# Two passes of an expert layer as one pipeline, with fewer weight slots and a shorter normalisation in the graph stage

## The diff under test

The passes are one stream of units: at its seam the next units' rows are requested as soon as the rows that they need have landed, which GpSimd counts, and no engine empties its pipeline. The ring of weights has two slots instead of four, a layer is loaded by itself, and the biases of each unit are loaded by a transfer of their own. In the graph stage one statistics instruction takes two rows of 128 (interleaved), the square root has one step of third order and one of second in place of three of second, the scale factors are ready before the last gated sum, the row slots are placed at the start of a turn instead of its middle, ranks are multiplied at the end of TensorE's turn for a chunk younger by one, and normalised chunks are handed on in halves.

```diff
--- before.py
+++ after.py
...
-    WR, GR, AHEAD = 4, 16, 4
+    WR, BR, GR, AHEAD = 2, 4, 16, 4
...
                                  rows[bass.ds(at, TILE)].rearrange("(p j) k -> p (j k)", j=BLK)).then_inc(s_got[g], 16)
 
-            def weights_in(t, both):
-                held, new = sp.snap(both & 8, min_val=0, max_val=8), sp.snap(both & 7, min_val=0, max_val=E - 1)
-                w = t.slot(WR)
-                sp.to_reg(new)
-                with sp.If_ne(sp.to_reg(held), 8):
-                    wait_turn(sp, s_y, 1, t, 1 - WR)
-                    sp.dma_start(wt[:, w, :].bitcast(F32), w_dram[bass.ds(new, 1)].rearrange("a p h -> (a p) h")).then_inc(s_wt[w], 16)
-                with sp.Else():
-                    wait_turn(sp, s_y, 1, t, 1 - WR)
-                    sp.sem_inc(s_wt[w], 16)
...
+            def layer_in(t, code_, layer):
+
+                if t.real:
+                    held, new = sp.snap(code_ & 8, min_val=0, max_val=8), sp.snap(code_ & 7, min_val=0, max_val=E - 1)
+                    k = t.slot(WR)
+                    dst, sems = ((w1_t, s_w1), (w2_t, s_w2))[layer]
+                    sp.to_reg(new)
+                    with sp.If_ne(sp.to_reg(held), 8):
+
+                        if layer == 0:
+                            wait_turn(sp, s_mm1, 2, t, 2 - 2 * WR)
+                        else:
+                            wait_turn(sp, s_mm2, 1, t, 1 - WR)
+                        sp.dma_start(dst[:, k].bitcast(F32).rearrange("p k h -> p (k h)"),
+                                     w_dram[bass.ds(new, 1), layer].rearrange("a p h -> (a p) h")).then_inc(sems[k], 16)
+                    with sp.Else():
+
+                        wait_slot(sp, sems, 16, t, 0)
+                        sp.sem_inc(sems[k], 16)
+
+            def biases_in(t, code_):
+                if t.real:
+                    new = sp.snap(code_ & 7, min_val=0, max_val=E - 1)
+                    k = t.slot(BR)
+                    wait_turn(sp, s_y, 1, t, 1 - BR)
+                    sp.dma_start(b_t[:, k], b_dram[bass.ds(new, 1)].rearrange("a p k -> (a p) k")).then_inc(s_bt[k], 16)
+
+            def step(t, now, then, rows_too=True):
+                layer_in(t.on(1), then, 0)
+                biases_in(t.on(1), then)
+                layer_in(t, now, 1)
+                if rows_too:
+                    rows_in(t.on(AHEAD), now)
...
+            def second_pass(until):
...
+                for k in range(AHEAD):
+                    sp.wait_ge(s_landed, needs[k])
+                    rows_in(unit_at(NU + k), early[k])
+                now = codes(NU, until - NU + 1)
+                for k in range(until - NU):
+                    step(unit_at(NU + k), now[k], now[k + 1], rows_too=False)
+                    if k + AHEAD < EARLY:
+                        sp.wait_ge(s_landed, needs[k + AHEAD])
+                    else:
+                        sp.wait_ge(s_landed, NU + 1)
+                    rows_in(unit_at(NU + k + AHEAD), now[k])
...
-                    for i in range(GR):
-                        sp.wait_ge(s_out[i], 16 * BLK * ((NU + GR - 1 - i) // GR))
...
-            begin(NU, NU + WR)
-            written_out(NU + WR, LOAD_SPANS[1][0] * UT)
+            second_pass(LOAD_SPANS[1][0] * UT)
...
+            def landed(t):
+                g = t.slot(GR)
+                wait_apart(pool, s_const, s_out[g], 16 * BLK,
+                           Turn(t.group, (t.step - g) // GR, t.unroll // GR, UNITS // GR), 16 * BLK)
+                pool.sem_inc(s_landed, 1)
...
-                    last.then_inc(s_h, 1)
+                        if b % 4 == 3:
+                            last.then_inc(s_h, 1)
...
+                if pl.real:
...
+                    wait_turn(dve, s_rank, 1, pl, 1)
+                    wait_turn(dve, s_rw, 1, pl, 1)
+                    own(dve.tensor_tensor(ranked[:], ps_rank, hot[:, :, 1:G + 1], ALU.mult))
...
+                    with nc.allow_low_precision(reason="whole numbers, one of them not zero"):
+                        own(dve.tensor_reduce(slot_low[:, pl.slot(4), :], by_pass[:, 0], AX_X, ALU.add))
+                        dve.tensor_reduce(row_i[:, pl.slot(4), :, NEXT_AT], by_pass[:, 1], AX_X, ALU.add).then_inc(s_slot, 1)
...
-                    for b in range(G):
-                        own(dve.bn_stats(stats[:, 0, b, :], xs[:, one.slot(4), b, :]))
+                    for b in range(0, G, 2):
+                        own(dve.bn_stats(stats[:, 0, b:b + 2, :].rearrange("p g k -> p (g k)"),
+                                         xs[:, one.slot(4), b:b + 2, :].rearrange("p g d -> p d g")))
...
+                var, a, c, w, y = (ln_tmp[:, i] for i in range(5))
+                mean, squares = stats[:, :, :, 1], stats[:, :, :, 2]
...
+                    own(dve.tensor_scalar(var, squares, 1.0 / D, EPS, ALU.mult, ALU.add))
...
+                    own(dve.tensor_scalar(ln_bits[:, 0], var.bitcast(I32), 1, None, ALU.logical_shift_right))
...
+                    own(dve.tensor_scalar(ln_bits[:, 1], ln_bits[:, 0], -1.0, RSQRT_SEED, ALU.mult, ALU.add))
...
+                    own(dve.tensor_tensor(a, now, now, ALU.mult))
...
+                    own(dve.tensor_tensor(w, a, var, ALU.mult))
...
+                    own(dve.scalar_tensor_tensor(out=c, in0=w, scalar=-10.0 / 3.0, in1=w, op0=ALU.add, op1=ALU.mult))
...
+                    own(dve.scalar_tensor_tensor(out=y, in0=c, scalar=5.0, in1=now, op0=ALU.add, op1=ALU.mult))
...
+                    own(dve.tensor_tensor(a, y, y, ALU.mult))
...
+                    own(dve.scalar_tensor_tensor(out=c, in0=a, scalar=-0.5 * 0.375 ** 3, in1=var, op0=ALU.mult, op1=ALU.mult))
...
+                    if one.real:
+                        wait_turn(dve, s_h, 2, one, 0)
+                    else:
+                        dve.wait_ge(s_h, 2 * CHUNKS)
+                    wait_turn(dve, s_h2, 2, two, 0)
+                    own(dve.scalar_tensor_tensor(out=rstd[:], in0=c, scalar=1.5 * 0.375, in1=y, op0=ALU.add, op1=ALU.mult))
                 times_out(7)
                 add_loop(6)
                 own.sync()
                 if norms:
-                    own(dve.scalar_tensor_tensor(out=c, in0=a, scalar=-0.5, in1=var, op0=ALU.mult, op1=ALU.mult))
+                    dve.scalar_tensor_tensor(out=shift[:], in0=mean, scalar=-1.0, in1=rstd[:],
+                                             op0=ALU.mult, op1=ALU.mult).then_inc(s_norms, 1)
                 add_loop(7)
...
-                    own(dve.scalar_tensor_tensor(out=dd, in0=c, scalar=1.5, in1=y, op0=ALU.add, op1=ALU.mult))
-                own.sync()
-                if norms:
-                    own(dve.tensor_tensor(a, dd, dd, ALU.mult))
-                own.sync()
-                if norms:
-                    own(dve.scalar_tensor_tensor(out=c, in0=a, scalar=-0.5, in1=var, op0=ALU.mult, op1=ALU.mult))
-                own.sync()
-                if norms:
-                    if one.real:
-                        wait_turn(dve, s_h, 1, one, 0)
-                    else:
-                        dve.wait_ge(s_h, CHUNKS)
-                    wait_turn(dve, s_h2, 1, two, 0)
-                    own(dve.scalar_tensor_tensor(out=rstd[:], in0=c, scalar=1.5, in1=dd, op0=ALU.add, op1=ALU.mult))
-                own.sync()
+
+                    wait_turn(dve, s_norms, 1, t, 1)
                 if mid.real:
                     wait_turn(dve, s_tout, 2, mid, 2)
-                if norms:
-                    dve.scalar_tensor_tensor(out=shift[:], in0=msum, scalar=-0.5, in1=rstd[:],
-                                             op0=ALU.mult, op1=ALU.mult).then_inc(s_norms, 1)
                 if isinstance(t.index, int) and t.index == 0:
                     matrices()
...
             def turn(t):
                 one, two = t.back(1), t.back(4)
                 products(t.back(2), [0])
-                ranks(t.back(LAG))
-
                 h2t_before = (s_h2t, 2, two)
                 if one.real:
                     transposed(one, lambda b: hs[:, one.slot(2), b, :], s_h, s_ht_ps, h2t_before, -1)
                 products(t.back(2), [1])
+                if one.real:
+
+                    wait_turn(pe, s_slot, 1, t.back(5), 0)
+                small(one, s_ht, hT, gate_w, lambda b: ps_gate[:, b, 0:3], s_sig, s_gate)
                 if two.real:
                     transposed(two, lambda b: row[:, two.slot(4), b, 0:P], s_h2, s_h2t_ps,
                                *(((s_ht, 2, one), 1) if one.real else (h2t_before, -1)))
-                if one.real:
-
-                    wait_turn(pe, s_slot, 1, t.back(LAG), 1)
-                small(one, s_ht, hT, gate_w, lambda b: ps_gate[:, b, 0:3], s_sig, s_gate)
                 small(two, s_h2t, h2T, wg_s, lambda b: ps_logit[:, b, :], s_lsum, s_logit)
+                ranks(t.back(5))
...
             def step(t):
-                if isinstance(t.index, int) and t.index % NU == 0:
-                    if t.index:
```

(169 more changed lines are left out.)

46 lines of the change are left out of this document (19 added, 27 removed).

## What the kernel has to compute

```python
x, adj = (128, 128, 128), (128, 128)
h = layernorm(x)                                   # (x - m) / sqrt(v + 1e-5)
origin = where(adj <= 0, adj, 1.0)
msg_in = (einsum('mn,bnd->bmd', origin * adj, h) + edge_bias) * sigmoid(h @ gate_weight + bias_gate)
msg_out = (einsum('mn,bnd->bmd', origin.T * adj, h) + out_edge_bias) * sigmoid(h @ out_gate_weight + out_bias_gate)
x = x + relu(msg_in + msg_out + h * sigmoid(h @ loop_gate))
xf = layernorm(x).reshape(-1, 128)
logits = xf @ Wg + bg                              # 8 experts
top_w, top_i = top_k(logits, 2); top_w = softmax(top_w)
for e in range(8):                                 # W1 128x512, W2 512x128
    out += w_dense[:, e:e+1] * (gelu(xf @ W1[e] + b1[e]) @ W2[e] + b2[e])
x = x + out
```

## Where the time went without the edit

| what | us |
|---|---|
| median of three runs | 911.18 |
| the profiled execution's own time | 920.41 |
| its span in the trace | 918.7 |
| TensorE busy | 714.8 (78%) |
| VectorE busy | 664.3 (72%) |
| ScalarE busy | 516.4 (56%) |
| GpSimd busy | 481.8 (52%) |
| 0 to 345 us, graph stage: VectorE / TensorE busy | 265.1 / 234.3 |
| 345 to 400 us, tables and first units: TensorE busy | 24.3 |

### One profiled run, no edit

One profiled execution on the slowest core, in us unless ns is written; L12 is line 12 of the kernel. 1 busy time (PEld: TensorE's weight loads), 2 busy tenths in 40 slices (PEclk: granted clock), 3 DMA queues, 4 the chain that ended last, 5 costly groups with the idle time before them and its releaser, 6 DMA issues.

```text
span 918.7 us, 18721 instructions
## 1 busy us (share of the span) xinstructions
PE 714.8 (78%) x5002; PEld 633.7 (69%) x5002; DVE 664.3 (72%) x2378; ACT 516.4 (56%) x1388; POOL 481.8 (52%) x459
## 2 busy tenths in 40 slices
PE   3867777777877320598889899987589999899993
PEld 2544555455655320598889898987589999899992
DVE  7769887778878832387768777876377878768773
ACT  4656674565547310375656566654366667666661
POOL 1212565334543555055667766567054778658654
PEclk9878878877978555699999999999699999999997
DMA  8683643223211225557794774545484434243320
GB/s 265 55 243 92 206 158 139 76 70 98 93 65 48 76 80 132 234 164 291 245 368 143 243 302 143 158 128 185 172 332 120 118 115 126 85 126 120 113 69 18
DMA packets 75133, 138.07 MB, mean 150 GB/s; under 512 B 17183, under 2 KB 38056, under 8 KB 71096
## 3 DMA queue, kind: packets, MB, share of 16 engines
q1 hardware_dynamic: 57720, 94.80, 33.4%
q0 software_dynamic: 17344, 42.51, 13.2%
HBM read 82.67 MB, written 56.99 MB: 152 GB/s over the span
## 4 chain that ended last, share of the span: by engine, by line
PE 38%; issue 18%; DVE 13%; DMA 12%; ACT 7%; SPq 5%; another core or an unknown queue 3%; POOL 2%; POOLq 0%; ACTq 0%; DVEq 0%
DMA wt<-w_split 7%; PE bank L1110 6%; PE bank L1108 5%; PE bank L1127 5%; PE bank L1109 5%; PE bank L1122 5%; PE bank L1123 5%; PE bank L1097 3%; DVE t_sum L756 3%; PE bank L1136 3%; SPq L417 2%; ACT hs L600 2%; DVE t_sum L748 2%; DMA rows<-row 2%
## 5 line engine op out<-in xcount | busy, mean ns | idle before, releaser
L656 ACT ACTIVATE act_f<-bank,wt 128x256 f32<-128x256 f32 x560 | 221.9, 478 | 67.1 <-PE bank L1110 46.0
L552 POOL DMA_INDIRECT rows<-row,to_row x140 | 165.1, 1179 | 118.7 <-DVE row L981 76.8
L549 POOL DMA_INDIRECT out_dram<-row,to_row x140 | 164.5, 1175 | 100.7 <-DVE row L981 58.3
L520 POOL DMA_INDIRECT rows<-row,slot_low x128 | 127.0, 992 | 131.5 <-DVE row L780 95.4
L1108 PE MATMUL bank<-in_hi,wt 128*128 128x256 f32 x560 | 162.4, 290 | 18.5 <-DMA wt<-w_split 14.7
L969 DVE TENSOR_TENSOR act_lo<-act_f,act_hi 128x1024 fp32r<-128x1024 f32 x140 | 170.3, 1217 | 0.1
L1110 PE MATMUL bank<-in_hi,wt 128*128 128x256 f32 x560 | 159.0, 284 | 0.0
L1109 PE MATMUL bank<-in_lo,wt 128*128 128x256 f32 x560 | 159.0, 284 | 0.0
L1122 PE MATMUL bank<-act_hi,wt 128*128 128x256 f32 x560 | 150.6, 302 | 0.0
L1123 PE MATMUL bank<-act_hi,wt 128*128 128x256 f32 x560 | 138.8, 281 | 0.0
L663 ACT ACTIVATE y_t<-bank,wt 128x256 f32<-128x256 f32 x140 | 66.7, 477 | 102.3 <-PE bank L1127 69.7
(11 more groups left out here) (158 smaller groups left out, 1336.2 us busy)
## 6 DMA issues: line engine op xcount, KB each, us to landing
row<-rows SPq DMA_DIRECT2D x140, 260.0 KB
wt<-w_split SPq DMA_DIRECT2D x31, 1026.5 KB
xs<-in_x_dram SPq DMA_DIRECT2D x16, 512.0 KB, 3.7
w_split<-w_split_s SPq DMA_DIRECT2D x8, 1024.0 KB
w_in<-in_L_ffn_W_dram SPq DMA_DIRECT2D x16, 256.0 KB
rows<-row SPq DMA_DIRECT2D x14, 260.0 KB, 6.6
rows<-row,to_row POOLq DMA_INDIRECT x140
out_dram<-row,to_row POOLq DMA_INDIRECT x140
```

Source lines behind the costliest of these rows:

```text
L520: pool.indirect_dma_start(out=rows, out_offset=bass.IndirectOffsetOnAxis(ap=slot_low[:, r, b:b + 1], axis=0), in_=row[:, r, b, :], in_offs ...
L549: pool.indirect_dma_start(out=out_rows, out_offset=at, in_=got[:, g, j, P:2 * P], in_offset=None, bounds_check=TOKENS - 1, oob_is_err=Fals ...
L552: pool.indirect_dma_start(out=rows, out_offset=at, in_=got[:, g, j, :], in_offset=None, bounds_check=NROWS - 1, oob_is_err=False).then_inc ...
L656: act.activation(act_f[:, s, c, :], ps_h[s][:, c, :], ACT.Gelu, bias=b_t[:, w, c:c + 1]).then_inc(s_act, 1)
```

## A guess before measuring

The prediction took VectorE's chain to bound the graph stage, with ScalarE limiting the gain, and a full TensorE the unit stage. It summed 911 - 40 - 14 - 6 = 851 us, range 828 to 886.

## Timing with the edit

New time over old: 1.0164, so slower.

The changed kernel took 931.61 us (median of 10 runs) beside 922.04 us for the kernel before (10 runs, the three first ones among them): a ratio of 1.0164, 95% interval 1.0109 to 1.0218. It is slower by 1.6%. The profiled execution took 929.01 us, its span 927.3 us.

The account below looks back on a forecast made before the run.

Parts of the forecast that it names:

- 40 us forecast: Graph stage: shorter VectorE work was to save 2.5 us a turn, about 40 us over 16 turns.
- 2.5 us a turn: Graph stage: 1.9 us tail goes, statistics save 1 us; ScalarE's normalisations and the ranks hold the gain to 2.5 us.
- 14 us forecast: Stretch across the passes: 186 matmuls need 24 of its 40 us; one pipeline gives back about 14 us.
- 6 us forecast: First pass of the unit stage: 228 of 240 us needed; half the weight bytes give back about 6 us.
- Hidden if SyncE's queue keeps ahead: Unit stage: the extra load of biases for each unit costs nothing if SyncE's queue keeps ahead.
- the way named for a slower end: Unit stage, two weight slots: 140 units each wait 0.65 us on SyncE, 91 us, about 945 us; slower given 0.07.
- The base: Whole kernel: the time before the change, taken as 911 us, from which the savings were subtracted.

## Afterwards

### Why the prediction was wrong

**The main cause.** Two kinds of wait ate the gain, and together cost more than the rest of the change brought. In the graph stage VectorE and ScalarE waited for releases that came late while GpSimd's scatters were under way; in the unit stage TensorE waited for SyncE, which no longer ran far enough ahead. With the old order inside a graph turn and a ring of eight bias slots the kernel took 896.7 us in place of 931.6, 2% under the kernel before; each of the two alone gave 19 us.

**The graph stage: 40 us forecast, 0.9 us measured.** The forecast step was "2.5 us a turn": VectorE is the chain, the short operations at its end go, 1 us of statistics is saved, and only ScalarE's normalisations and the ranks hold back the rest. The VectorE work was sized rightly (3.35 us of statistics in place of 4.43). What failed is the wait that the sum put at nothing: the time from an engine's result to the release of the next engine. It stood in the trace of the kernel before: ScalarE waited 63.8 us in ten turns for the release of the gates' sigmoid, which came 5 to 8 us after the gates' products (in the turn at 181 us, 0.3 us after the last packet of the chunk's scatters). After it the normalisations had at most 0.6 us left to wait for VectorE's scale factors, so VectorE's chain was hardly the longer of the two.

In the changed kernel late releases reached VectorE's chain of short dependent operations as well: its late waits for its own results rose from 20.4 to 55.5 us, and the turn went from 18.8 to 19.1 us. With GpSimd made to wait after the fourth of a chunk's eight scatters, and nothing else, these waits fell to 5.0 us, the sigmoid came 0.2 us after its products on average (3.5 without the pause), the turn fell to 16.4 us, and the first unit began 31.9 us earlier. That kernel took 911.5 us and not less because its unit stage was 12.6 us longer, for a reason that stays open. So 2.4 us a turn against the 18.8 us before was to be had, nearly the size forecast; late releases took it away. With the old order of the turn alone put back, the turn was 17.0 us and the kernel 912.7 us.

**The stretch between the passes: 14 us forecast.** The longest gap between two units there fell from 24.0 to 14.6 us, 9.4 us. The rest stayed since SyncE's queue is in order: the second pass's first rows are requested, at 639.40 us, behind its first weights, which wait for the product of the unit two before and are issued at 632.60, and behind two reads of the table with their unpacking (634.4 to 639.1). It then waited for no landing, so the rows could have been requested earlier. The mechanism was right, the size too large.

**Half the bytes of weights: 6 us forecast.** From unit 0 to unit 68 the kernel before took 248.7 us, the changed one 251.2, and the changed one with eight bias slots 245.6. So about 3 us, once the next point is out of the way, though TensorE's waits for weights from 390 to 640 us fell from 11.9 us to 3.3, and to 1.7 with eight bias slots; where the rest went is open.

**"Hidden if SyncE's queue keeps ahead": it did not.** A longer chain of SyncE was also the way named for a slower end, with two weight slots and 0.65 us for each of 140 units (the forecast's 851 and the 91 us of this way make 942 us, not 945). The direction was right and the place wrong: it is no toll on each unit but a stop where SyncE begins a group of 16 units and reads and unpacks 17 codes, which hold where a unit's rows lie and which expert it needs. TensorE waited 21.9 us at six such starts, 1.2 us in the kernel before; four times two units stood 8.7 to 10.1 us apart, where 3.3 is the median. The ring of four bias slots keeps SyncE only about two units ahead of TensorE. At one such start SyncE issued nothing for 13 us and TensorE waited 5.0 us, then ran its first matmuls at 0.42 us in place of 0.28, at a granted clock of 0.50. With eight bias slots, one constant, TensorE's waits at these starts fell to 6.0 us and the kernel took 912.3 us.

On what those 13 us are, the Trainium skill, Runtime: NRT & Kernel Launch, "Instruction fetch mechanics", has two points. A taken branch can force a fetch of instructions before execution goes on; the trace agrees, with 3.3 us between the loop's branch and the next instruction and a packet of an instruction queue, at 803.49 us, in between. It puts a register load at about 200 ns a register, which for 17 would be 3.4 us by its figure, an estimate; the trace has 2.36 us for the 17 codes, so the measurement is lower here. It is no steady rate: a load of 11 codes between the passes took 5.23 us.

**The base.** The forecast started from 911 us, the median of three runs; ten runs have it at 922 us. That explains 11 us of the distance between 851 and 931.6, not the sign.

### What to carry to other kernels

Count the distance by which an in-order issuing queue runs ahead as a resource: a ring of four small buffers can take it away, and the bill comes where the queue has its longest single job. Before a chain is shortened, read the long waits beside it, also those that the profile puts down to no instruction ("remote"): a late release that ends just before the chain does is the next limit. When work off the critical path is moved earlier, look up what its traffic does to the handoffs that now run beside it; a bounded number of transfers in flight can be worth more than an early start. A formula shortened on the busiest engine pays only where its waits shrink too.

### What was not expected of the hardware

While GpSimd's indirect scatters of a chunk were under way, releases between other engines came late, even VectorE's wait for its own result: in the changed kernel 0.03 us on average up to 4 us after the first scatter, 0.6 to 1.7 us from then to the end. At that distance the average over steps of 2 us was at most 0.2 us with the old order put back and 0.4 us in the kernel before, but there the gates' sigmoid was released 5 to 8 us late in each turn. A pause after the fourth scatter removed nearly all of both. That the scatters in flight cause it is shown by that run; by which path they hold the releases up stays open.

Why VectorE's own waits grew with the new order stays open too. One candidate is ruled out by the traces: the load of the next chunk, 512 KB, is issued about 1.6 us after a chunk's first scatter in the changed kernel, and at least 3 us before it in the kernel before and with the old order. But the first chunk without a load beside it (scatters from 261.7 us) has 4.5 us of these waits, as the chunks before it have (3.7 to 4.6 us).
